# Expert products closer to their tile, and VectorE's small work between its large

**Trace summary.** The page is one execution under the profiler, slowest core; times in us unless marked ns, Lnnn a source line. Parts: engine busy times, 40 slices in busy tenths (PEclk is TensorE's granted clock), DMA queues, the critical chain, the costliest instruction groups (busy, mean ns, idle before and its releaser), DMA issues.

```text
span 1143.0 us, 18472 instructions; the slowest of 8 cores (1129.8 to 1143.0 us)
## 1 busy us (share of the span) xinstructions
PE 874.3 (76%) x5736; PEld 554.1 (48%) x5736; DVE 848.8 (74%) x1316; ACT 567.0 (50%) x1345; POOL 269.2 (24%) x283
## 2 busy tenths in 40 slices
PE   2998568887778778777877788787787777788765
PEld 1445445555445555455544455454555454555421
DVE  3117888788887878687887878787878878777863
ACT  2224466555545556455545555555545455555420
POOL 4000102232322313132323213122323232121210
PEclk9899789899999989899889989899989999998997
DMA  8999807989998999989998999999997999899993
GB/s 139 176 253 164 170 7 122 168 151 175 167 174 158 168 168 185 173 131 181 169 175 147 172 174 174 168 151 175 176 177 135 179 161 179 148 162 171 169 176 85
DMA packets 36095, 184.29 MB, mean 161 GB/s; under 512 B 4384, under 2 KB 4512, under 8 KB 18976
## 3 DMA queue, kind: packets, MB, share of 16 engines
q0 software_dynamic: 21456, 148.91, 81.3%
q1 hardware_dynamic: 14544, 34.22, 9.4%
HBM read 311.04 MB, written 16.78 MB: 287 GB/s over the span
## 4 chain that ended last, share of the span: by engine, by line
DVE 42%; PE 27%; ACT 14%; issue 10%; DMA 5%; DVEq 2%; ACTq 0%; POOL 0%; SPq 0%; POOLq 0%
PE O_ps L491 8%; DVE work L806 7%; PE K_ps L449 6%; ACT work L546 6%; ACT work L554 5%; DVE yb L844 4%; DVE work L803 4%; DVE yb L838 4%; PE Q_ps L449 4%; DVE work L784 3%; DMA ew<-ew,idx 3%; ACT xnT L513 3%; DVE yb L849 3%; DVE yb L854 2%; DVE work L776 2%
## 5 line engine op out<-in xcount | busy, mean ns | idle before, releaser
L476 PE MATMUL E_ps<-ew,xnT 128*128 128x512 bf16 x1024 | 235.1, 383 | 12.2 <-DMA ew<-ew,idx 12.0
L315 POOL DMA_INDIRECT ew<-ew,idx x128 | 193.8, 1514 | 151.1 <-issue 65.5
L491 PE MATMUL O_ps<-wo_sb,retT 128*128 128x512 bf16 x512 | 146.5, 438 | 96.0 <-DVE yb L844 96.0
L546 ACT ACTIVATE work<-K_ps,bcol 128x256 f32<-128x256 f32 x128 | 53.7, 471 | 218.4 <-PE K_ps L449 218.0
L476 PEld LDWEIGHTS E_ps<-ew,xnT 128*128 128x128 bf16 x1024 | 100.4, 98 | 122.7 <-issue 17.4
L784 DVE TENSOR_TENSOR_SCAN work<-mask,work 128x1024 f32<-128x1024 bf16 x64 | 146.7, 2292 | 6.6
L272 POOL TENSOR_TENSOR ptmp<-mv,epsc 128x1 f32<-128x1 f32 x32 | 10.4, 326 | 579.3 <-DVE mv L591 579.2
L449 PE MATMUL Q_ps<-xnT,wcq_sb 128*128 128x256 bf16 x1024 | 141.3, 298 | 0.0
L491 PEld LDWEIGHTS O_ps<-wo_sb,retT 128*128 128x128 bf16 x512 | 52.6, 111 | 179.2 <-issue 144.4
L573 ACT ACTIVATE work<-work 128x1024 f32<-128x1024 f32 x64 | 67.7, 1057 | 137.8 <-DVE work L806 137.8
L449 PE MATMUL K_ps<-xnT,wck_sb 128*128 128x256 bf16 x1024 | 134.2, 289 | 0.0
(11 more groups left out here) (112 smaller groups left out, 1035.6 us busy)
## 6 DMA issues: line engine op xcount, KB each, us to landing
xb<-x SPq DMA_DIRECT2D x32, 512.0 KB, 20.2
out<-yb SPq DMA_DIRECT2D x64, 256.0 KB, 12.6
ew<-wkp POOLq DMA_DIRECT2D x2, 1024.0 KB, 12.4
wcq_sb<-wk POOLq DMA_DIRECT2D x4, 512.0 KB, 20.4
ew<-wqp POOLq DMA_DIRECT2D x2, 1024.0 KB, 34.3
work<-wq POOLq DMA_DIRECT2D x4, 512.0 KB, 44.7
ew<-wo POOLq DMA_DIRECT2D x4, 512.0 KB, 51.0
xb<-wo POOLq DMA_DIRECT2D x4, 512.0 KB, 59.6
```

What stands on the lines that cost most here:

```text
L315: g.indirect_dma_start(out=ew[k][:], out_offset=None, in_=ew_h, in_offset=IndirectOffsetOnAxis(idx[:, i % 16:i % 16 + 1], 0), element_offs ...
L476: i = t.matmul(E_ps[:, :], xnT_of(hc // 4, j, h), ew[q][:, j * 512:(j + 1) * 512], start=(ex == 0 and j == 0), stop=(ex == 1 and j == NJ - 1))
L491: i = t.matmul(O_ps[:, :], retT[(hc // 4) % 2][:, f * ROWS + h * 128: f * ROWS + (h + 1) * 128], W["wo"][:, f * D + k * 512:f * D + (k + 1 ...
L546: i = s.activation(out=u_b[:, w * 512 + f * ROWS:w * 512 + (f + 1) * ROWS], in_=bank[:, f * ROWS:(f + 1) * ROWS], func=AF.Tanh, bias=bcol[ ...
```

**Old kernel.**

| what | value |
|---|---|
| time, median of 3 | 1143.24 us |
| the profiled execution's own time; its span | 1144.8 us; 1143.0 us |
| TensorE busy, granted clock | 874.3 us (76%), 0.921 |
| VectorE busy | 848.8 us (74%) |
| ScalarE busy | 567.0 us (50%) |
| gathers and other software DMA, share of the 16 engines | 81.3% (148.91 MB) |
| x, out and other hardware DMA | 9.4% (34.22 MB) |
| chain of waits, by engine | DVE 42%, PE 27%, ACT 14%, issue 10%, DMA 5% |

**Computes.**

```python
xn = layernorm(x)
k, v, q = xn @ Wk.T + bk, xn @ Wv.T + bv, xn @ Wq.T + bq
kp = tanh(k @ Wkp.T + bkp) * phase_scale
qp = tanh(q @ Wqp.T + bqp) * phase_scale
mr, mi = cumsum(v * cos(kp)), cumsum(v * sin(kp))   # inside chunks of 64 rows
ret = (mr * cos(qp) + mi * sin(qp)) / sqrt(1024)
s = xn + layernorm(ret) @ Wo.T + bo
proj = mean of xn over each chunk of 128 rows @ hyperplanes    # 6 numbers
e1 = bits(proj > 0); e2 = e1 with the bit of the smallest |proj| flipped
g = silu(0.5 * (xn @ E[e1] + xn @ E[e2]))           # two of 64 experts a chunk
out = x + s * g
```

**Modification.** The expert product of `hc` moves from step `hc + 4` to `hc + 2`, its silu to the step behind, `gb` gets three buffers, and GpSimd's gathers follow (`ELAG`). TensorE's O moves from the end of its step to between Q and V, and VectorE's last four operations come one step earlier (`n - 5`), so that the loop has two steps less. In VectorE's step the statistics of x (`bn`), of `retT`, and the gate logic, cut into eight parts, stand between the large operations; each waits for its own input's producer and no longer for the operation just before it. The normalised x for the transposes (`xn_half`) comes from the end of the step to between the two phase operations. Some start-up products use `S_ps` in place of `E_ps`. The diff, cut:

```diff
-LAST = NSTEP + 7
+LAST = NSTEP + 5
+ELAG = 2
+NG = 3
...
-        gb = sb("gb", [128, 2 * 512], F32)
+        gb = sb("gb", [128, NG * 512], F32)
...
-                while done < 2 * NHC and done - NSL < 2 * (n - 4 + 1):
+                while done < 2 * NHC and done - NSL < 2 * (n - ELAG + 1):
...
+            def out_product(hc):
+
+                        t.wait_ge(v_bo, 1)
+                    else:
+                        t.wait_ge(v_att, hc)
...
+                        if nm == "wcq":
+                            out_product(n - 5)
+                else:
+                    out_product(n - 5)
...
-                hc = n - 4
+                hc = n - ELAG
                 if 0 <= hc < NHC:
-                    if hc == 0:
-                        t.wait_ge(v_bo, 1)
-                    else:
+                    if hc > 0:
                         t.wait_ge(a_silu, hc)
...
-                hc = n - 5
-                    if hc > 0:
-                        t.wait_ge(v_att, hc)
...
-                hc = n - 5
+                hc = n - ELAG - 1
                 if 0 <= hc < NHC:
                     s.wait_ge(p_E, 2 * hc + 2)
-                    if hc >= 2:
+                    if hc >= NG:
+                        s.wait_ge(v_sg, hc - NG + 1)
+                    else:
+                        s.wait_ge(p_lnb, 2)
+                    s.activation(out=gb[:, (hc % NG) * 512:(hc % NG + 1) * 512], in_=E_ps[:, :],
                                  func=AF.Silu, scale=0.5).then_inc(a_silu, 1)
...
                     own.tell(i, v_vt, m + 1)
...
+                if c_st is not None:
+                    v.wait_ge(p_st, c_st + 1)
...
+                    at_s = own.tell(v.tensor_copy(out=stt_c[:, 0:2], in_=S_ps[:, 0:2]),
+                                    v_stat, c_st + 1)
+                if c_bn is not None:
+                    bn_half(c_bn, 0)
+                if binds:
+                    v.wait_ge(v_vt, m + 1)
+                    at_a = own.inc(v.tensor_tensor_scan(out=w1, data0=mask[:], data1=w1,
+                                                        initial=0.0, op0=ALU.mult, op1=ALU.add))
...
+                if c_bn is not None:
+                    at_b = bn_half(c_bn, 1)
...
+                if c_bn is not None:
+                    bn_join(c_bn, at_b)
...
+                    at_k = own.inc(v.tensor_scalar(out=w1, in0=u_b, scalar1=MAGIC,
+                                                   scalar2=MAGIC, op0=ALU.add,
+                                                   op1=ALU.subtract))
+                if gated:
+                    at_g = gate_5(at_g)
+                if n + 5 < 4 * NT:
+                    xn_half(n + 5)
+                if phases:
+                    own.wait_for(at_k)
                     own.tell(v.tensor_tensor(out=w1, in0=w1, in1=u_b, op=ALU.subtract),
                              v_r, n + 1)
...
-                hc = n - 6
-                if 0 <= hc < NHC:
+
+                hc = n - 5
+                last = 0 <= hc < NHC
+                if last:
...
+                if gated:
+                    at_g = gate_6(at_g)
+                if n % 4 == 3 and tt + 1 < NT:
+                    at_g = gate_products(tt + 1)
...
+                if gated:
+                    gate_8(at_g, tt)
+                if last:
+                    v.wait_ge(v_sg, hc + 1)
                     own.tell(v.tensor_tensor(out=y, in0=y, in1=xs, op=ALU.add), v_out, hc + 1)
-                if n % 4 == 3 and tt + 1 < NT:
-                    gate_products(tt + 1)
-                if n % 4 == 0 and n > 0 and tt < NT:
-                    gate_logic(tt)
-                if n % 2 == 0 and (n + 6) // 2 < NC:
-                    bn((n + 6) // 2)
-                if n + 5 < 4 * NT:
-                    xn_half(n + 5)
...
```

More of the change, by code:

```diff
@@ L44, in inc @@
         self.last = (self.sem, self.n)
+        return self.last
     def tell(self, inst, sem, value):
@@ L48, in tell, with wait_for @@
         self.last = (sem, value)
+        return self.last
+    def wait_for(self, at):
+        self.eng.wait_ge(at[0], at[1])
     def wait(self):
@@ L409, in tensor_program @@
             t.wait_ge(v_accg, 1)
-            for half, bank in ((0, E_ps), (1, O_ps)):
+            for half, bank in ((0, S_ps), (1, O_ps)):
                 t.matmul(bank[:, :], ones_f[:], yb[:, half * 512:half * 512 + 512],
@@ L414, in tensor_program @@
             t.wait_ge(a_fold, 32)
+            def out_product(hc):
+                if 0 <= hc < NHC:
+                    if hc == 0:
+                        t.wait_ge(v_bo, 1)
+                    else:
+                        t.wait_ge(v_att, hc)
+                    h, k = (hc % 4) // 2, hc % 2
+                    t.wait_ge(v_ret, 4 * (hc // 4) + 4)
+                    for f in range(NJ):
+                        i = t.matmul(O_ps[:, :],
+                                     retT[(hc // 4) % 2][:, f * ROWS + h * 128:
+                                                         f * ROWS + (h + 1) * 128],
+                                     W["wo"][:, f * D + k * 512:f * D + (k + 1) * 512],
+                                     start=(f == 0), stop=(f == NJ - 1))
+                    i.then_inc(p_O, 1)
             for n in range(LAST):
@@ L421, in tensor_program @@
                     t.wait_ge(a_sq, c + 1)
-                    if c > 0:
+                    if c == 0:
+                        t.wait_ge(v_bo, 1)
+                    else:
                         t.wait_ge(v_stat, c)
@@ L461, in tensor_program @@
                     t.wait_ge(v_wo, 16)
-                    for half, bank in ((0, E_ps), (1, O_ps)):
-                        t.matmul(bank[:, :], ones_f[:], gb[:, half * 512:half * 512 + 512],
+                    for half, bank in ((0, S_ps), (1, O_ps)):
+                        t.matmul(bank[:, :], ones_f[:],
+                                 gb[:, 512 + half * 512:1024 + half * 512],
                                  start=True, stop=True).then_inc(p_lnb, 1)
-                hc = n - 4
+                hc = n - ELAG
                 if 0 <= hc < NHC:
-                    if hc == 0:
-                        t.wait_ge(v_bo, 1)
-                    else:
+                    if hc > 0:
                         t.wait_ge(a_silu, hc)
@@ L528, in scalar_program @@
                 tt, st_ = n // 4, n % 4
-                hc = n - 5
+                hc = n - ELAG - 1
                 if 0 <= hc < NHC:
                     s.wait_ge(p_E, 2 * hc + 2)
-                    if hc >= 2:
-                        s.wait_ge(v_sg, hc - 1)
-                    s.activation(out=gb[:, (hc % 2) * 512:(hc % 2 + 1) * 512], in_=E_ps[:, :],
+                    if hc >= NG:
+                        s.wait_ge(v_sg, hc - NG + 1)
+                    else:
+                        s.wait_ge(p_lnb, 2)
+                    s.activation(out=gb[:, (hc % NG) * 512:(hc % NG + 1) * 512], in_=E_ps[:, :],
                                  func=AF.Silu, scale=0.5).then_inc(a_silu, 1)
@@ L583, in vector_program, with bn_half, bn_join @@
             own = Own(v, v_own)
+            def bn_half(c, k):
+                v.wait_ge(d_x[c % NX], 16 * (c // NX + 1))
+                return own.inc(v.bn_stats(out=bst[:, k * 6:k * 6 + 6],
+                                          in_=xb[c % NX][:, k * 512:k * 512 + 512]))
+            def bn_join(c, at):
+                own.wait_for(at)
+                own.tell(v.bn_aggr(out=mv[:, 2 * c:2 * c + 2], in_=bst[:]), v_bn, c + 1)
             def bn(c):
-                v.wait_ge(d_x[c % NX], 16 * (c // NX + 1))
                 own.wait()
[L588 to L591, removed]
+                bn_half(c, 0)
+                bn_join(c, bn_half(c, 1))
             def xn_half(G):
@@ L608, in gate_products @@
                     v.wait_ge(p_gate, tt)
-                own.wait()
-                own.inc(v.tensor_tensor(
+                return own.inc(v.tensor_tensor(
                     out=Gp[:].rearrange("p (h i j) -> p h i j", h=2, i=6),
@@ L615, in gate_products, with gate_sums @@
                         .broadcast_to([128, 2, 6, 8]), op=ALU.mult))
-                own.wait()
+            def gate_sums(tt):
                 own.tell(v.tensor_reduce(out=Gr[:], in_=Gp[:].rearrange("p (m j) -> p m j", j=8),
@@ L623, in gate_read @@
                 own.tell(v.tensor_copy(out=gt[:, 0:12], in_=T_ps[:, 0:12]), v_proj, tt + 1)
[L625 to L630, removed]
+            pr, ab, mn = gt[:, 0:12], gt[:, 12:24], gt[:, 24:26]
+            pb, sg, key, mk = gt[:, 26:38], gt[:, 38:50], gt[:, 50:62], gt[:, 62:64]
@@ L631, in gate_logic, with by_chunk, gate_1 @@
+            e1, e2 = gt[:, 64:66], gt[:, 66:68]
+            fl = gt[:, 68:80]
+            def by_chunk(a):
+                return a.rearrange("p (h i) -> p h i", h=2)
+            def gate_1(tt):
+                v.wait_ge(v_proj, tt + 1)
                 own.inc(v.tensor_scalar(out=ab.bitcast(I32), in0=pr.bitcast(I32),
```

(142 more changed lines are left out.)

9 lines of the change are left out of this document (removed).

**Effect.** Faster: a run takes 7.0% less time than it did.

| | median | range | ratio to before |
|---|---|---|---|
| before | 1141.58 us | 1138.35 to 1145.28 | |
| changed | 1061.33 us | 1055.08 to 1067.37 | 0.9296, 95% interval 0.9233 to 0.9358 |

The profiled execution took 1060.95 us, its span is 1059.4 us on the slowest core. In some executions of this program the cores of one die show a lower granted clock and take longer; the times and ratios here leave those executions out.

What follows compares the result with a forecast made beforehand. The prediction took the engines' chained waits and a DMA dry for part of each tile as the bounds, with DMA setting the pace afterwards: 1143 - 65 (16 tiles) - 6 (end) = 1072 us, 8 times in 10 between 1042 and 1112 us.

Steps and rivals of the forecast that it cites:

- That the transfers would set the pace: Gathers in the middle of the run: DMA sets the pace with little idle, about 59.5 us a tile, 4.1 us less.
- That the out product's wait was what the change had to remove: End of TensorE's step: the out product waits 96.0 us for VectorE, the next K behind it; the change removes that wait.
- That the DMA ran dry because GpSimd waited for the statistics of x: End of VectorE's step: GpSimd waits there and issues no gathers from 589.18 to 615.05, leaving the DMA 5.3 us dry.
- The engines' own pace: VectorE's step: 12.6 us of work, some 13.5 us with gaps, or 54 us a tile, under the DMA's need.
- The start and the end: Whole run: 65 us less over 16 tiles, about 6 us less from two fewer steps at the end.
- The way to the other side: Each tile's turn: late indices empty the queue, the expert product stalls; 66 us a tile, about 1180 us; chance of slower 0.08.

**Why the prediction was right, and where its reason was wrong.**

**The main cause.** VectorE's new order inside a step, small operations between the large ones and what others wait for earlier, takes the engines from slower than the transfers to faster, and the transfers then set the time. With this order, and more buffers for the expert's result, as the only change inside a step, the kernel before went from 1139.8 to 1066.7 us (ratio 0.9351), nearly the whole of the change's 0.9296, and its DMA share in the middle of the run rose to the 1.02 of the changed kernel. With the order alone put back, the changed kernel took 1089.4 us in place of 1061.3, and the wait of TensorE's transposes for the normalised x was 151.0 us in place of 14.1.

**That the transfers would set the pace: right.** The prediction took the 63.6 us of a tile (four of the 64 steps), less the 5.3 us in which the DMA was dry, as the floor of 58.3 us, and expected 59.5. Four tiles in the middle measured 58.8 us each, and the mean from the second to the last is 57.7. With the gathers halved the changed kernel fell to 943.5 us and the kernel before only to 1129.6 us, so the limit changed sides, and the transfers keep at least 118 us from the engines.

**That the out product's wait was what the change had to remove: the step that failed.** The prediction read the 96.0 us that TensorE's out product waited for VectorE as the thing that bound the engines. Moved alone, the out product gave 44 us (1095.5 us); but with everything else changed and it put back, the time was 1052.2 us, no worse. The out product's move and VectorE's order are in large part substitutes: either makes the engines faster, but the order alone reaches the pace of the transfers (1066.7 us), and what the move adds to it goes under them, while the order still takes 26 us off the kernel with the move (1095.5 to 1069.1 us). That the move does add is seen with the gathers halved, 991.6 us without it and 943.5 with it. The prediction named the place of a small operation, the statistics of x, only as the reason why GpSimd issued late, and gave VectorE's order no time of its own.

**That the DMA ran dry because GpSimd waited for the statistics of x: right, but the statistics' place was only part of it.** With the out product moved alone, they still came at the end of VectorE's step and GpSimd still waited 498.5 us for them (579.2 before), yet the DMA share was already 0.97, 0.99 and 0.94. In one tile of each trace GpSimd's longest wait for them was 17.0 us in place of 23.0, and the dry part, at shares 0.92 and 0.48 for 8 us, came to (0.08 + 0.52) x 4 = 2.4 us in place of 5.3. So shorter steps alone took half of it away. And in the changed kernel GpSimd issues nothing for as long as before, some 25 us a tile, at a DMA share of 1.02: such a pause is covered when enough gathers were queued ahead of it.

**The engines' own pace: 13.5 us a step forecast, 12.5 measured** with halved gathers. The term added the gaps between VectorE's operations as they were; the new order takes the short ones from 95.1 to 30.7 us in all and lets more operations overlap. It did not enter the result, since the transfers were slower.

**The start and the end.** The prediction gave 65 us for 16 shorter tiles and 6 us for the two steps less at the end. Nothing came from the end (-2.7 us); the first expert product began 32.5 us earlier, which the sum left out; and the stretch from there to the last gave 53.8 us, not 65. That the sum came within 11 us of 1061.3 is in part luck, since these misses partly cancel. The early start is mostly lent: with the expert products at their old distance, four steps, the first came at 165.9 us, yet the time was 1069.1 us, only 8 us more, because the stretch behind it was 16.5 us shorter. In the changed kernel the DMA share is 0.55 between 158 and 186 us, where GpSimd waited 24.1 us for the second tile's indices. Counted from there, by the first gather of each tile, the start gave 14.9 us (169.6 us in place of 184.5) and the 14 tiles to the sixteenth 877.0 - 807.4 = 69.6 us, 5.0 a tile where 4.1 was forecast. The shorter distance of the expert products was worth 6, 8 and 14 us in the three pairs of runs that differ in it alone; only in the last pair do the intervals of the ratios lie apart.

**The way to the other side,** late indices that leave the queue empty at each tile's turn, came at the second tile alone. GpSimd did wait for them throughout, 291.9 us in 12 waits of up to 24.9 us, but the gathers queued ahead kept the DMA share at 1.02 in the middle of the run, and what TensorE waited for gathers (149.9 us) is the price of the saturated transfers.

**What VectorE's order does.** Two things can be read, and they were not tried apart. VectorE's own step is shorter with the same number of instructions, for an operation that does not wait for the one in front starts about 0.08 us ahead of its end and one that waits 0.11 us behind it. With the order alone the busy time fell from 848.8 to 798.8 us and the short gaps from 95.1 to 29.5 us in all; with the out product moved alone they were 849.3 and 99.0, so both go with the order. And what others wait for comes earlier: the transposes' wait for the normalised x fell from 76.1 us to 16.8 with the order alone. How the 73 us divide between the two, and how much of them belongs to the two further buffers for the expert's result that this run also had (ScalarE had waited 22.2 us for a free one before), stays open. In the changed kernel, with its three buffers kept, the old order cost 28 us; ScalarE waited 26.1 us for a free buffer then. The Trainium skill ("VectorE: DVE Perf Modes", The DRAIN you can't avoid) says that the flush between operations cannot be skipped by chaining them without semaphores, and that eight copies took the same time with a semaphore after each and with one after the last. This trace does not agree for this mix of operations: a pair without a wait stands 0.19 us closer than a pair with one. The same page of the Trainium skill (Two Vector instructions with no wait between them) lets only a held instruction wait until every earlier one has finished, and with that the trace agrees.

**What to carry to other kernels.**

Work out each limit on its own before counting a wait as gain: here the transfers allowed 58.8 us a tile, VectorE's order alone brought the engines under that, and a further way to make them faster was worth nothing until transfers shrink. A part that gives 44 us alone may give nothing in company, so test a cause by taking it out of the full change as well as by putting it alone into the old kernel. On an engine that is full of short dependent chains, put an independent operation between two dependent ones, and the work that others wait for early; the two together took 73 us here, and were not tried apart.

**What the runs showed of the hardware.**

A VectorE operation that did not wait for the one in front began 0.08 us ahead of its recorded end, where one that waited began 0.11 us behind it; over 64 steps with the same 1316 instructions the new order took the busy time from 848.8 us to 799.0 and the short gaps from 95.1 us to 30.7. The next step for this kernel would be its gathers: halving them was worth 118 us, and TensorE and VectorE were each busy 94% of the time in the middle of that run.
